# Reordering the last groups of a cross-attention and expert kernel: flips, squares, moments and fillers

## The edit

In group 29 on TensorE, the second flips of the probabilities move from behind the output product of group 28 to between its first and second two heads. ScalarE squares two heads of the queries of group 31 in that slot and the other two in the slot of group 30, behind the exponentials. On VectorE the statistics of the residual move behind the scaling of the first probabilities in group 29, and in the last group the second low half of the probabilities moves ahead of the logits' bias. Eight filler flips instead of four run before the last gated flip.

```
-            def squares(ps, ss, done, inc):
-                for h in range(REP):
+            def squares(ps, ss, done, inc, heads=range(REP)):
+                for h in heads:
                     head = ps[:, h * HD:(h + 1) * HD]
                     ins = a_.activation(head, head, ACT.Square, accum_out=ss[:, h:h + 1])
-                ins.then_inc(done, inc)
+                if heads[-1] == REP - 1:
+                    ins.then_inc(done, inc)
...
                 act.wait_ge(s_qve, g + 2)
-                q_squares(g + 2)
+                q_squares(g + 2, heads=range(2))
                 p_high(g, 1)
...
                 exponential(g, 2)
                 exponential(g, 3)
+                q_squares(g + 1, heads=range(2, REP))
                 att_high(g, GROUPS - 2)
...
                 v_.tensor_tensor(x2[:, :], ps_o[:, 0:D], x_res[:, :], ALU.add).then_inc(s_x2, KV)
-                dve.wait_ge(s_x2, g - s)
-                v_.bn_stats(bn6[:, 1, :], x2[:, :]).then_inc(s_bn2, KV)
                 reciprocals(g, 0)
                 dve.wait_ge(s_rec[0], g + 1)
                 v_.tensor_tensor(probs[:, 0:2, :], probs[:, 0:2, :],
                                  rsums_dve.unsqueeze(2).to_broadcast([P, 2, KEYS]), ALU.mult).then_inc(s_pn_dve, 1)
+                dve.wait_ge(s_x2, g - s)
+                v_.bn_stats(bn6[:, 1, :], x2[:, :]).then_inc(s_bn2, KV)
...
                 p_low(g, 0)
+                p_low(g, 1)
                 logit_bias(first)
-                p_low(g, 1)
...
-                output(g - 1, s - 1)
+                output(g - 1, s - 1, range(2))
                 p_flip(g, 1)
+                output(g - 1, s - 1, range(2, REP))
...
                 if n == TAIL_TO - 1:
-                    keep_busy(4, ps_s[0])
+                    keep_busy(8, ps_s[0])
```

More of the change, by code:

```diff
@@ L576, in x_hi, with squares, q_squares @@
                 copy(xT_hi[p][:, :, :].rearrange("p t n -> p (t n)"), ps_tr[:, 0:D]).then_inc(s_xThi, KV)
-            def squares(ps, ss, done, inc):
-                for h in range(REP):
+            def squares(ps, ss, done, inc, heads=range(REP)):
+                for h in heads:
                     head = ps[:, h * HD:(h + 1) * HD]
                     ins = a_.activation(head, head, ACT.Square, accum_out=ss[:, h:h + 1])
-                ins.then_inc(done, inc)
-            def q_squares(g, ps=ps_q):
+                if heads[-1] == REP - 1:
+                    ins.then_inc(done, inc)
+            def q_squares(g, ps=ps_q, heads=range(REP)):
                 act.wait_ge(s_qprod, g + 1)
-                squares(ps, qss, s_qsq, 1)
+                squares(ps, qss, s_qsq, 1, heads)
             def k_squares(u, ps=ps_kv):
```

## The program it belongs to

```
x = x + attention(layernorm(x), ctx, Wq, Wk, Wv, Wo, q_norm_w, k_norm_w, pos, itok)
#   q = rope(rms_norm(x Wq)); k = rope(rms_norm([ctx; x] Wk)); v = [ctx; x] Wv
#   probs = softmax(q k^T / sqrt(128)); attn = probs v; out = attn Wo^T
x = x + experts(layernorm(x), router_w, down_w, up_w)
#   gate = softmax(x router^T) kept for the top 2 of 8
#   out = sum_e gate_e * silu(x down_e) up_e
```

## Where the time went without the edit

| | |
|---|---|
| time, median of 3 runs (lowest to highest) | 322.58 us (321.64 to 323.28) |
| profiled execution: its own time / its span | 323.05 / 321.3 us |
| TensorE busy (share of the span) | 309.7 us (96%) |
| VectorE, ScalarE, GpSimd busy | 88%, 75%, 70% |
| mean granted TensorE clock | 0.989 |
| chain that ended last, by engine | PE 79%, DVE 10%, ACT 3%, POOL 3% |
| one square of the queries (L581, 128x128) | 279 ns mean |
| four squares of group 31 | first starts at 294.18, fourth at 295.01 us |

### Its profile

The page is one execution under the profiler, slowest core; times in us unless marked ns, Lnnn a source line. Parts: engine busy times, 40 slices in busy tenths (PEclk is TensorE's granted clock), DMA queues, the critical chain, the costliest instruction groups (busy, mean ns, idle before and its releaser), DMA issues.

```text
span 321.3 us, 6642 instructions
## 1 busy us (share of the span) xinstructions
PE 309.7 (96%) x1914; PEld 263.6 (82%) x1914; DVE 282.7 (88%) x622; ACT 242.1 (75%) x877; POOL 226.2 (70%) x351
## 2 busy tenths in 40 slices
PE   7997999999999999999999999999999999998984
PEld 7474778888888889889888888889888888887863
DVE  4799998999989998999889998899889988888873
ACT  2798898768787777677887777678887777687731
POOL 5799969888878788387785788487784794465200
PEclk9999999999999999999999999999999999999995
DMA  7902321201000100001000100001000100001000
GB/s 237 338 4 67 100 82 65 68 16 35 1 2 17 50 2 1 0 19 51 0 1 18 45 5 0 0 16 49 0 0 0 34 2 0 2 1 34 2 0 33
DMA packets 7081, 11.23 MB, mean 35 GB/s; under 512 B 912, under 2 KB 5392, under 8 KB 7056
## 3 DMA queue, kind: packets, MB, share of 16 engines
q1 hardware_dynamic: 6480, 9.62, 9.1%
q0 software_dynamic: 288, 1.05, 1.0%
q10 hardware_dynamic: 288, 0.26, 0.2%
HBM read 9.88 MB, written 1.05 MB: 34 GB/s over the span
## 4 chain that ended last, share of the span: by engine, by line
PE 79%; DVE 10%; issue 3%; ACT 3%; POOL 3%; DMA 1%; DVEq 0%; SPq 0%; POOLq 0%; ACTq 0%
PE ps_tr L1239 9%; PE ps_pT L1239 7%; PE ps_o L1234 5%; PE ps_s L1234 4%; PE ps_s L1236 4%; PE ps_o L1235 4%; PE ps_o L1236 4%; PE ps_s L1235 4%; PE ps_q L1235 4%; PE ps_q L1236 4%; PE ps_q L1234 4%; PE ps_kv L1236 4%; PE ps_kv L1235 3%; PE ps_pT L1235 3%; PE ps_pT L1234 3%; PE ps_pT L1236 3%
## 5 line engine op out<-in xcount | busy, mean ns | idle before, releaser
L696 ACT ACTIVATE probs<-ps_s,sbias,qscale 128x256 f32<-128x256 f32 x116 | 64.3, 562 | 35.1 <-DVE sbias L961 34.9
L821 DVE TENSOR_TENSOR pT_lo<-ps_pT,pT_hi 128x512 fp32r<-128x512 f32 x64 | 43.6, 683 | 6.5 <-ACT pT_hi L565 6.4
L565 ACT ACTIVATE pT_hi<-ps_pT 128x512 fp32r<-128x512 f32 x64 | 38.1, 598 | 8.6 <-PE ps_pT L1239 8.6
L263 POOL TENSOR_TENSOR qrot<-qprod 128x256 f32<-128x256 f32 x31 | 22.9, 738 | 29.3 <-DVE qprod L855 28.9
L1239 PE MATMUL ps_pT<-ident,probs 128*128 128x128 f32 x256 | 38.2, 273 | 1.4 <-DVE probs L990 0.5
L1234 PE MATMUL ps_s<-kT_lo,qT_hi 128*128 128x256 f32 x128 | 38.7, 303 | 0.3 <-DVE qT_lo L821 0.2
L470 POOL TENSOR_TENSOR probs<-probs,rsums_pool 128x512 f32<-128x512 f32 x31 | 32.9, 1060 | 8.6 <-DVE rsums_pool L1191 8.6
L855 DVE TENSOR_TENSOR qprod<-ps_q,q_tab 128x1024 f32<-128x1024 f32 x31 | 37.8, 1221 | 0.9 <-PE ps_q L1259 0.2
L954 DVE TENSOR_REDUCE ps_o<-ps_s 128x2 f32<-128x512 f32 x58 | 37.4, 687 | 0.4 <-PE ps_s L1236 0.4
L1239 PEld LDWEIGHTS ps_pT<-ident,probs 128*128 128x128 f32 x256 | 30.6, 140 | 8.1 <-issue 1.3
L1236 PE MATMUL ps_s<-kT_hi,qT_hi 128*128 128x256 f32 x128 | 36.0, 281 | 0.0
(11 more groups left out here) (240 smaller groups left out, 993.4 us busy)
## 6 DMA issues: line engine op xcount, KB each, us to landing
w_raw<-in_weights SPq DMA_DIRECT2D x9, 512.0 KB, 3.4
x_ln<-in_x SPq DMA_DIRECT2D x8, 128.0 KB, 2.3
w_hi<-in_weights POOLq DMA_DIRECT2D x2, 512.0 KB, 6.7
x_res<-in_x SPq DMA_DIRECT2D x8, 128.0 KB, 2.1
out<-later_tokens SPq DMA_DIRECT2D x8, 128.0 KB, 1.9
ctx_raw<-in_ctxT SPq DMA_DIRECT2D x6, 128.0 KB, 2.1
w_raw<-in_weights SPq DMA_DIRECT2D x2, 256.0 KB, 5.0
ffn_in_w<-in_experts_in SPq DMA_DIRECT2D x1, 136.0 KB, 5.7
```

What stands on the lines that cost most here:

```text
L565: return a_.activation(dst, src, ACT.Copy)
L696: ins = a_.activation(probs[:, h, :], ps_s[h // 2][:, (h % 2) * KEYS:(h % 2 + 1) * KEYS], ACT.Exp, bias=sbias[:, h:h + 1], scale=qscale[:, ...
L821: return v_.tensor_tensor(dst, src, hi.bitcast(F32), ALU.subtract)
```

## On the chip

About level: a run takes 0.28% less time than it did.

Over 19 runs each, the kernel with the change took 321.91 us (320.74 to 322.73) and the kernel before 322.61 us (321.64 to 323.56). The ratio is 0.9972, with a 95% interval of 0.9961 to 0.9983. That is about 0.9 us less by the ratio (0.0028 x 322.6), or 0.7 us by the two medians. It is faster, but by less than half a per cent.

What follows compares the result with a forecast made beforehand. It took the bound to be a relay from TensorE through ScalarE and VectorE back to TensorE, no single engine. Minus 0.15, minus 0.17, and plus 0.2 or minus 0.6, weighted about minus 0.3, gave 322.3 us; range 321.3 to 323.2.

Steps and rivals of the forecast that it cites:

- The fillers: End of the kernel: clock already at half, four more flips end past the last gated flip, plus 0.2 us.
- the lesser case: End of the kernel: the added flips keep or restore the full clock, which could give back about 0.6 us.
- The feared case: End of the kernel: flips at half clock end near 316.7, past the gated flip's 316.45, costing 0.2 us.
- The second flips and the squares: Group 29: flips about 0.65 us sooner, two late squares take back 0.55, about 0.15 us gained at group 31's bias.
- The moments: Group 29: first scaling some 0.3 us sooner, but same VectorE work follows and GpSimd holds the next step; no gain credited.
- the slower way: Late squares and later moments push the VectorE chain back 0.5 us, clock low: 323.3 us; slower by over 0.5% given 0.06.
- The swap: Last group: the values' matmul step falls from 0.29 us to its neighbours' 0.12, saving 0.17 us.

## Afterwards

### Why the prediction was right in range and class, and where it was wrong

The main cause of the measured 0.9 us is two gains of about the same size. The four reorderings of work bring the first gated flip 0.43 us nearer (24.73 to 24.30 us from a fixed operation of group 28). The eight fillers keep TensorE's clock at 2.4 GHz through the last matmul pair in most runs: it then takes 0.67 us instead of 1.19, and the flip ahead of it 0.30 instead of 0.45.

**The time.** The forecast was 322.3 us within 321.3 to 323.2, and no change beyond 0.5% as the likeliest case. Measured were 321.91 us and a ratio of 0.9972. The gain was foreseen at 0.3 us and came out at 0.7 by the medians. The range was 1.9 us wide and would have held no change at all (322.6) as well, so that the time fell inside it says little for the single steps. The two terms that were off, the fillers and the flips with the squares, were both put at too small a gain.

**The fillers: the step that failed.** The prediction took from the one trace of before that the clock had already fallen to half when the four fillers ran (1.06 us for four), and let eight end past the gated flip, at a cost of 0.2 us, with the full clock as the lesser case. The sum gave the fillers next to nothing. In fact they cost no delay where the clock is up: eight took 1.04 us and ended 0.9 us before the gated flip. And the clock is up in most runs.

Even with four fillers it had mostly not fallen when they began: in 19 of 30 timed runs of the kernel before the mean granted clock was 0.991 to 0.994, which for one fall is at most about 6.1 us at half (an estimate), and the fillers begin 6.75 us ahead of the end of the span (314.55 of 321.3). The one trace was of the other kind, at 0.989. With eight fillers the mean was 0.995 or more, so at most about 3.2 of 320 us at half, in 41 of 50 timed runs, and with four in none of 42, with or without the reorderings. The last matmul pair ends 2.7 us before the end of the span, so most such runs should have it at full clock, as all five traces of such runs do. With the change, 14 such runs averaged 321.61 us and the other five 322.41. Eight fillers alone on the kernel before gave a ratio of 0.9975 (0.9958 to 0.9992).

The feared case exists: in two traces with eight fillers the clock had fallen first, and the flips took 1.91 us, not twice 1.06. In one of them the pair took 1.19, and the flips ended as the gated flip was due, at no cost. In the other, with a mean of 0.995, the clock came back ahead of the pair (0.67), so such a mean is not always a clock that never fell. There the last gated flip came 5.55 us behind the first one instead of 5.34, but the gated activations that it flips were already 0.18 late by themselves, behind a product of the experts that ran partly at half clock (1.16 us instead of 0.69). Little or nothing of the 0.2 us that was feared is seen.

In a trace of the changed kernel with four fillers, TensorE was busy for 0.18 of one microsecond behind them, and the clock fell in the next. The Trainium skill, in "TensorE: Matmul & The Clock Gate", under "What's actually happening", says that the throttled clock is the default and that activity releases it. The runs agree, as four more flips raised the share of runs with a mean clock of 0.995 or more from 0 of 42 to 41 of 50.

**The second flips and the squares** (the split: the flips between the halves of group 28's output, the squares of group 31 shared between two slots). The prediction said that the flips move 0.65 us sooner, that the two late squares take back 0.55 of it, that the attention copy behind them hardly moves, and that only about 0.15 us is passed on. The mechanism held: measured from the fixed operation the flips moved by 0.75 us, the attention copy behind the two squares by 0.08 the other way (12.37 to 12.45), and the bias of group 31 came 0.23 sooner. Its two products before and, in the second block, after:

```profile
301.50 0.23 DVE L1090 TENSOR_TENSOR sbias<-last_max,qscale 128x2 f32<-128x2 f32 x2 [0.18 <-POOL qscale L434]
```

```profile
300.93 0.28 DVE L1092 TENSOR_TENSOR sbias<-last_max,qscale 128x2 f32<-128x2 f32 x2
```

Before, VectorE waited 0.18 us there for the scale that GpSimd makes; after, it did not wait. The size of the term was low. Put onto a kernel that has only the swap and the eight fillers, the split saved 0.36 us (24.48 to 24.12).

**The moments** (the residual's statistics behind the first scaling of group 29). Here the prediction credited nothing: the first scaling some 0.3 us sooner, the same VectorE work behind it, and GpSimd holding the next step. The scaling did come 0.22 us sooner, but the edit is not neutral. Without the split it saved 0.19 us (24.48 to 24.29): TensorE, not GpSimd, held the second flips there. With the split GpSimd does hold them, as the prediction said (its scaling ends at 293.84, the flips begin at 293.89), and there the edit cost 0.18 (24.12 to 24.30). The statistics no longer fill a wait of VectorE, the bias of the next group starts 0.32 us later, and then takes 0.67 us instead of 0.35 beside a GpSimd addition. So VectorE is pushed back as in the slower way that the prediction named, by less than the other parts gain. Of the four orders of group 29 that were measured, the split without the moments was the shortest.

**The swap** (the second low half of the last probabilities ahead of the logits' bias). The forecast of 0.17 us held. With the swap put back alone, the first gated flip came at 24.47 us instead of 24.30.

**The sum.** 0.43 us for the order of work. For the clock 0.4 (a pair at 1.06 us in a trace with four fillers, against 0.67) to 0.67 (the kernel before), in 41 of 50 runs: 0.3 to 0.55. Together that is 0.75 to 1.0 us, about the measured 0.9. The clock's share is an estimate from the mean clocks of the runs and the pair's durations in the traces. The timed ratios of the single parts have intervals of 0.3 to 0.4% and do not tell the parts from each other; the traces do.

### What to carry to other kernels

Before an operation is moved out of the way of the critical one, see whether it stands in a wait: the statistics were hidden there, and put VectorE back by 0.3 us where they went. Two edits that each shorten the same chain need not add up, so measure each with and without the other. And for steps of 0.2 us in 320 count from a common operation in the traces, as the runs alone scatter by 2 us.

### What the runs showed of the hardware

**A tail has no one clock.** In 19 runs of the changed kernel the mean granted clock lay between 0.989 and 1.000. In the traces of all variants it fell as early as 6.8 us ahead of the end of the span (314.5 of 321.3, the kernel before) and as late as 0.1 ahead of it (319.8 of 319.9, the change). In one, with the moments put back, it fell near 314.6 and came back near 318.0, in time for the last pair at 318.10; windows of that trace:

```profile
317.00:317.50 0.50, 0.50 (x3) 0.18 (x1) 0.22 (x2) 0.00 (x0) 0.00 (x0) 0.50 0.00 0
317.50:318.00 0.50, 0.08 (x1) 0.00 (x0) 0.00 (x0) 0.28 (x1) 0.00 (x0) 0.54 0.00 0
318.00:319.00 1.00, 0.67 (x2) 0.30 (x2) 0.13 (x1) 0.00 (x0) 0.00 (x0) 1.00 0.00 0
```

Half clock up to 318, full clock behind it. One profile of such a tail says little of the next run.

**A small VectorE operation waited out a GpSimd one.** The product that makes the bias, 128x2 numbers from two tiles in SBUF, took 0.35 us in the kernel before and 0.67 with the change, while the same operation right behind it took 0.15. In each of the eight traces the first one ended 0.02 us after the GpSimd addition that was running when it began (294.94 against 294.92 us before, 295.23 against 295.21 after). The Trainium skill, in "SBUF — State Buffer", under "Who interferes with whom", says that a VectorE instruction with two SBUF inputs contends with a GpSimd instruction that reads SBUF. The traces agree with it. With no GpSimd operation beside it, the same product for group 31 took 0.28 us for two with the change. No run here took the GpSimd addition away from group 30, so the cause is read from the coinciding ends and this comparison, and not shown by an experiment.
